# Mixture-of-experts kernel: the second expert product from two-part float32r operands instead of float32 ones

**Profile.** The page is one execution under the profiler, slowest core; times in us unless marked ns, Lnnn a source line. Parts: engine busy times, 40 slices in busy tenths (PEclk is TensorE's granted clock), DMA queues, the critical chain, the costliest instruction groups (busy, mean ns, idle before and its releaser), DMA issues.

```text
span 1360.4 us, 25046 instructions
## 1 busy us (share of the span) xinstructions
PE 1203.4 (88%) x6900; PEld 887.1 (65%) x6901; DVE 664.3 (49%) x2076; ACT 524.5 (39%) x1005; POOL 410.2 (30%) x328
## 2 busy tenths in 40 slices
PE   5543999999958999999999999999986399999997
PEld 4543999999955445555554555455443399999997
DVE  6662222222224876877777777767742422222221
ACT  4001222222212275666666565656663022222221
POOL 3776444444431000020303030110211334444444
PEclk9999999999988699999999999999988599999999
DMA  9636888888746825453435454554001579888885
GB/s 300 219 106 207 211 213 208 216 209 211 212 96 124 157 48 110 79 136 71 122 67 128 74 110 95 91 129 64 33 23 41 152 215 214 211 210 209 211 210 111
DMA packets 139880, 199.03 MB, mean 146 GB/s; under 512 B 18464, under 2 KB 77856, under 8 KB 139552
## 3 DMA queue, kind: packets, MB, share of 16 engines
q1 hardware_dynamic: 110320, 159.61, 45.1%
q0 software_dynamic: 27456, 36.46, 14.2%
q10 hardware_dynamic: 2032, 2.12, 0.9%
HBM read 136.13 MB, written 63.87 MB: 147 GB/s over the span
## 4 chain that ended last, share of the span: by engine, by line
PE 72%; DVE 9%; ACT 6%; issue 6%; POOL 4%; DMA 1%; ACTq 1%; SPq 0%; POOLq 0%; DVEq 0%
PE ps L592 19%; PE ps L603 18%; PE ps L866 7%; PE ps L830 7%; PE ps L886 6%; PE ps L731 4%; POOL xs_lists L454 4%; DVE mx L855 4%; PE ps L582 2%; ACT probs L873 2%; PE ps L932 2%; PE ps L738 2%; PE ps L357 2%; ACT scratch L717 1%; DVE stats L291 1%
## 5 line engine op out<-in xcount | busy, mean ns | idle before, releaser
L855 DVE TENSOR_REDUCE mx<-ps 128x1 f32<-128x512 f32 x512 | 332.9, 683 | 131.6 <-PE ps L830 130.0
L873 ACT ACTIVATE probs<-ps 128x512 f32<-128x512 f32 x512 | 293.5, 602 | 210.6 <-PE ps L866 203.3
L592 PE MATMUL ps<-xT,scratch 128*128 128x128 f32 x2304 | 283.7, 277 | 0.0
L603 PE MATMUL ps<-w2s,parts 128*128 x1152 | 272.2, 379 | 0.0
L592 PEld LDWEIGHTS ps<-xT,scratch 128*128 128x128 f32 x2304 | 271.8, 194 | 0.1
L635 DVE TENSOR_SCALAR attn<-ps,wrow 128x256 f32<-128x256 f32 x144 | 69.6, 484 | 408.8 <-PE ps L603 268.9
L830 PE MATMUL ps<-kst,qst 128*128 128x512 f32 x512 | 254.6, 506 | 9.9 <-DVE mx L855 6.4
L866 PE MATMUL ps<-qst,kst 128*128 128x512 f32 x512 | 216.9, 426 | 9.3 <-ACT probs L873 6.4
L603 PEld LDWEIGHTS ps<-w2s,parts 128*128 128x128 f32 x1152 | 208.0, 190 | 22.4
L621 ACT ACTIVATE parts<-ps 128x512 f32<-128x512 f32 x144 | 86.0, 597 | 209.1 <-PE ps L592 209.1
L325 POOL TENSOR_TENSOR rstd<-veps,mhalf 128x4 f32<-128x4 f32 x24 | 24.8, 1032 | 460.1 <-DVE veps L300 460.0
(11 more groups left out here) (147 smaller groups left out, 895.7 us busy)
## 6 DMA issues: line engine op xcount, KB each, us to landing
scratch<-in_L_ffn_W SPq DMA_DIRECT2D x144, 512.0 KB, 4.0
parts<-xs_lists SPq DMA_DIRECT2D x144, 130.0 KB, 2.4
qst<-qk_parts SPq DMA_DIRECT2D x96, 128.0 KB, 4.5
kst<-qk_parts SPq DMA_DIRECT2D x90, 128.0 KB, 5.9
qk_parts<-parts SPq DMA_DIRECT2D x28, 256.0 KB
qk_parts<-scratch SPq DMA_DIRECT2D x28, 256.0 KB
x<-in_L_attn_X SPq DMA_DIRECT2D x8, 512.0 KB, 5.4
w2s<-in_L_ffn_W SPq DMA_DIRECT2D x8, 512.0 KB, 6.9
```

What stands on the lines that cost most here:

```text
L592: mm = nc.tensor.matmul(ps[:, 2 + w, j * P:(j + 1) * P], w1_ring[:, (u + 3) % 4, c, j * P:(j + 1) * P], xsT[:, w, c * P:(c + 1) * P], star ...
L603: mm = nc.tensor.matmul(ps[:, 6 + w, 0:D], hidT[:, w, c * P:(c + 1) * P], w2s[:, ds(e, 1), c:c + 1, :].rearrange("p a b f -> p (a b f)"), ...
L855: nc.vector.tensor_reduce(mx[:, U % 2, col:col + 1], ps[:, max_bank(U, s), :], AXX, ALU.max).then_inc(s_red, 1)
L873: nc.scalar.activation(probs[:, (32 * U + s) % PSLOTS, :], ps[:, 4 + s % 2, :], ACT.Exp, scale=LOGIT_SCALE).then_inc(s_exp, 1)
```

**Timings so far.**

- time, median of 3 runs (lowest to highest): 1363.63 us (1361.5 to 1364.37)
- the profiled execution, its own time: 1362.19 us
- its span in the profile: 1360.4 us
- busy over the span: TensorE, VectorE, ScalarE, GpSimd: 88%, 49%, 39%, 30%
- 160 to 220 us (first expert stage): TensorE busy, granted clock, DMA share, GB/s: 60.00 us, 1.00, 0.86, 213
- 375 to 390 us, the same: 15.00 us, 1.00, 0.60, 118
- 390 to 405 us, the same: 3.72 us, 0.71, 0.45, 97
- 1000 to 1060 us, the same: 43.23 us, 0.82, 0.08, 28
- 1060 to 1120 us, the same: 39.80 us, 0.78, 0.71, 201
- 1120 to 1240 us (second expert stage), the same: 120.00 us, 1.00, 0.86, 211
- 1350 to 1360 us, the same: 2.95 us, 0.78, 0.33, 39

**Task.**

```python
def ffn(x, Wg, W1, W2):                 # 4096 tokens, D=256, F=512, E=8 experts, 2 of them per token
    probs = jax.nn.softmax(xt @ Wg, axis=-1)
    topw, topi = jax.lax.top_k(probs, 2)
    combine = ...                       # the two weights of each token, normalised
    h = jax.nn.relu(jnp.einsum('nd,edf->enf', xt, W1))
    y = jnp.einsum('enf,efd->end', h, W2)
    out = jnp.einsum('ne,end->nd', combine, y)
x = x + 0.5 * ffn(layernorm(x), Wg, W1, W2)
x = x + attention(layernorm(x), W_qkv, b_qkv, W_out, b_out)    # 8 batches of 512 tokens, 16 heads of 16
x = x + 0.5 * ffn(layernorm(x), Wg, W1, W2)
```

**Patch.** The output of the relu is split: ScalarE writes relu(h) as float32r (`hidT_h`), VectorE writes what that leaves out, max(h, 0) - `hidT_h`, as float32r (`hidT_l`). W2 is split in the same way, once, during the routing stage; its loads are issued from ScalarE's queue. High and low part of W2 lie side by side, so that one operand of 512 columns spans both: `hidT_h` times both parts fills the two halves of a PSUM bank, `hidT_l` times the high part is added into the first half. VectorE joins the halves while it weights them. The low parts of W2 share their SBUF with two thirds of the k stack: they are stored to DRAM at the start of the first expert stage and loaded again after the last attention scores, and that part of the ones is filled after the first expert stage. The ring of W1 moves to the space of `probs`.

```diff
+    w2l_dram = nc.dram_tensor("w2_low_parts", [P, E, FC, D], F32, kind="Internal").ap()
...
-        scratch = sb("scratch", [P, TPB * (D + DX) + 4 * S])
-        w2s = sb("w2s", [P, E, FC, D])
...
-        kst = sb("kst", [P, 3, HU, S], F32R)
+        scratch = sb("scratch", [P, TPB * (D + DX)])
+        part2 = sb("part2", [P, 4, S], F32R)
+        hidT_h = sb("hidT_h", [P, 2, F], F32R)
+        hidT_l = sb("hidT_l", [P, 2, F], F32R)
+
+
+
+        kw = sb("kw", [P, E * FC * D + 3 * HU * S], F32R)
         qst = sb("qst", [P, 3, PAIRS, S], F32R)
...
-        w1_ring = scratch[:, 0:4 * DC * F].rearrange("p (r c f) -> p r c f", r=4, c=DC)
+        w2_raw = scratch[:, 0:2 * FC * D].rearrange("p (r c d) -> p r c d", r=2, c=FC)
+        kst = kw[:, E * FC * D:].rearrange("p (u g s) -> p u g s", u=3, g=HU)
+        w2hl = kw[:, 0:2 * E * FC * D].rearrange("p (t e c d) -> p t e c d", t=2, e=E, c=FC)
+        w2h, w2l = (kw[:, n * E * FC * D:(n + 1) * E * FC * D].rearrange("p (e c d) -> p e c d", e=E, c=FC)
...
         probs_flat = probs[:].rearrange("p r s -> p (r s)")
+        w1_ring = probs_flat[:, 0:4 * DC * F].rearrange("p (r c f) -> p r c f", r=4, c=DC)
...
-                eng.wait_ge(s_w, 16 * E)
+                eng.wait_ge(s_w2l, E)
+                if q is x1:
+                    eng.wait_ge(s_w2back, 16)
...
-                        ge(eng, q.relu, i - 2)
+                        ge(eng, q.low, i - 2)
...
-                        ge(eng, q.relu, i - 1)
+                        ge(eng, q.low, i - 1)
                         ge(eng, q.ysb, i - 3)
...
                         for c in range(FC):
-                            mm = nc.tensor.matmul(ps[:, 6 + w, 0:D], hidT[:, w, c * P:(c + 1) * P],
-                                                  w2s[:, ds(e, 1), c:c + 1, :].rearrange("p a b f -> p (a b f)"),
+                            if c:
+                                nc.tensor.matmul(ps[:, 6 + w, 0:D], hidT_l[:, w, (c - 1) * P:c * P],
+                                                 w2h[:, ds(e, 1), c - 1:c, :].rearrange("p a b d -> p (a b d)"),
+                                                 start=False, stop=False)
+                            if c == FC - 1:
+                                nc.tensor.matmul(ps[:, 6 + w, 0:D], hidT_l[:, w, c * P:(c + 1) * P],
+                                                 w2h[:, ds(e, 1), c:c + 1, :].rearrange("p a b d -> p (a b d)"),
+                                                 start=False, stop=False)
+                            mm = nc.tensor.matmul(ps[:, 6 + w, :].rearrange("p (t d) -> p t d", t=2),
+                                                  hidT_h[:, w, c * P:(c + 1) * P],
+                                                  w2hl[:, :, ds(e, 1), c:c + 1, :].rearrange("p t a b d -> p t (a b d)"),
                                                   start=(c == 0), stop=(c == FC - 1))
                         mm.then_inc(q.y, 1)
...
+                if q is x0:
+                    eng.wait_ge(s_w2l, E)
+                    eng.dma_start(w2l_dram[:], w2l.bitcast(F32)).then_inc(s_w2put, 16)
...
-                        nc.scalar.activation(hidT[:, w, :], ps[:, 2 + w, :], ACT.Relu).then_inc(q.relu, 1)
+                        nc.scalar.activation(hidT_h[:, w, :], ps[:, 2 + w, :], ACT.Relu).then_inc(q.relu, 1)
...
+                    if live(i, 1):
+                        w = (u + 1) % 2
+                        ge(eng, q.relu, i)
+                        ge(eng, q.y, i - 2)
+                        nc.vector.scalar_tensor_tensor(hidT_l[:, w, :], ps[:, 2 + w, :], 0.0,
+                                                       hidT_h[:, w, :].bitcast(F32), ALU.max, ALU.subtract
+                                                       ).then_inc(q.low, 1)
...
-                        nc.vector.tensor_scalar(ysb[:, v, :], ps[:, 6 + w, 0:D], wrow[:, v:v + 1], None, ALU.mult
-                                                ).then_inc(q.ysb, 1)
+                        nc.vector.tensor_scalar(ysb[:, v, :], ps[:, 6 + w, D:2 * D], wrow[:, v:v + 1], None, ALU.mult
+                                                ).then_inc(q.low_y, 1)
+                        eng.wait_ge(q.low_y, i - 1)
+                        nc.vector.scalar_tensor_tensor(ysb[:, v, :], ps[:, 6 + w, 0:D], wrow[:, v:v + 1], ysb[:, v, :],
+                                                       ALU.mult, ALU.add).then_inc(q.ysb, 1)
...
+        w2_rows = w2.rearrange("e (c p) f -> p e c f", p=P)
+
+        def act_w2_load(eng, e):
+            if e >= 2:
+                eng.wait_ge(s_w2l, e - 1)
+            eng.dma_start(w2_raw[:, e % 2], w2_rows[:, e]).then_inc(s_w[e % 2], 16)
+
+        def act_k_ones(eng, first, last):
+            for par in range(2):
+                row = 64 * par + 3 * DH
+                nc.scalar.copy(
+                    kst[:, first:last].rearrange("p u (g r) s -> p r (u g) s", r=2)[:, par],
+                    ident[:, row:row + 1].unsqueeze(2).broadcast_to([P, (last - first) * PAIRS, S])).then_inc(s_kones, 1)
+
+        def act_w2_high(eng, e):
+            eng.wait_ge(s_w[e % 2], 16 * (e // 2 + 1))
+            nc.scalar.copy(w2h[:, e], w2_raw[:, e % 2]).then_inc(s_w2h, 1)
+
+        def dve_w2_low(eng, e):
+            eng.wait_ge(s_w2h, e + 1)
+            nc.vector.tensor_tensor(w2l[:, e], w2_raw[:, e % 2], w2h[:, e].bitcast(F32), ALU.subtract
+                                    ).then_inc(s_w2l, 1)
+
...
                          (lambda: all_sent(eng, r0, ahead - 4)) if ahead >= 4 else None)
+            dve_w2_low(eng, g)
             if ahead is not None:
                 dve_route0_copy(eng, ahead)
...
                 act_route0_copy(eng, 1)
+            elif g + 1 < E:
+                act_w2_load(eng, g + 1)
+            act_w2_high(eng, g)
             if g + 2 < B:
                 act_route0_copy(eng, g + 2)
...
                 if g >= 3:
                     rows_in(g)
-                eng.dma_start(w2s[:, g:g + 1], w2_rows[:, g:g + 1]).then_inc(s_w, 16)
                 residual(g)
...
-            eng.wait_ge(s_kones, 2)
+            eng.wait_ge(s_kones, 4)
             sp_first(eng)
             for U in UNITS:
                 sp_unit(eng, U)
             all_sent(eng, r1, B - 2)
+            eng.wait_ge(s_sc, 32 * NU)
+            eng.dma_start(w2l.bitcast(F32), w2l_dram[:]).then_inc(s_w2back, 16)
             sp_result(eng, B - 1)
...
             eng.wait_ge(s_const, 3)
-            for par in range(2):
-                row = 64 * par + 3 * DH
-                nc.scalar.copy(
-                    kst[:].rearrange("p u (g r) s -> p r (u g) s", r=2)[:, par],
-                    ident[:, row:row + 1].unsqueeze(2).broadcast_to([P, 3 * PAIRS, S])).then_inc(s_kones, 1)
+            act_k_ones(eng, 2, 3)
+            for e in range(2):
+                act_w2_load(eng, e)
             act_route0_copy(eng, 0)
             for g in range(B):
...
+            eng.wait_ge(x0.y, TILES)
+            eng.wait_ge(s_w2put, 16)
+            act_k_ones(eng, 0, 2)
             act_first(eng)
```

More of the change, by code:

```diff
@@ L102, in macaron_kernel @@
         flat = parts[:].bitcast(F32)
-        w1_ring = scratch[:, 0:4 * DC * F].rearrange("p (r c f) -> p r c f", r=4, c=DC)
+        w2_raw = scratch[:, 0:2 * FC * D].rearrange("p (r c d) -> p r c d", r=2, c=FC)
+        kst = kw[:, E * FC * D:].rearrange("p (u g s) -> p u g s", u=3, g=HU)
+        w2hl = kw[:, 0:2 * E * FC * D].rearrange("p (t e c d) -> p t e c d", t=2, e=E, c=FC)
+        w2h, w2l = (kw[:, n * E * FC * D:(n + 1) * E * FC * D].rearrange("p (e c d) -> p e c d", e=E, c=FC)
+                    for n in range(2))
         xn_n = scratch[:, 0:TPB * D].rearrange("p (i d) -> p i d", d=D)
         xn_r = scratch[:, TPB * D:TPB * (D + DX)].rearrange("p (i d) -> p i d", d=DX)
-        part2 = scratch[:, TPB * (D + DX):TPB * (D + DX) + 4 * S].rearrange("p (n s) -> p n s", n=4).bitcast(F32R)
         xn_p = flat[:, 0:TPB * DX].rearrange("p (i d) -> p i d", d=DX)
@@ L115, in macaron_kernel @@
         xs = flat[:, 0:4 * DX].rearrange("p (r d) -> p r d", r=4)
-        hidT = flat[:, 4 * DX:4 * DX + 2 * F].rearrange("p (r d) -> p r d", r=2)
         attn_flat = attn[:].rearrange("p a q n -> p (a q n)")
@@ L180, in macaron_kernel @@
         s_x1_put = [sem(f"x_copied_to_sum{n}") for n in range(3)]
-        s_w = sem("ffn_weights_loaded")
+        s_w = [sem(f"w2_loaded_{w}") for w in ("even", "odd")]
+        s_w2h = sem("w2_high_made")
+        s_w2l = sem("w2_low_made")
+        s_w2put = sem("w2_low_stored")
+        s_w2back = sem("w2_low_reloaded")
         s_wg = sem("gate_weights_loaded")
@@ L236, in __init__ @@
                 self.relu = sem(n + "_hidden_relu")
+                self.low = sem(n + "_hidden_low_made")
+                self.low_y = sem(n + "_w2_low_part_weighted")
                 self.y = sem(n + "_y_made")
@@ L1358, in _ @@
         def _(eng):
-            w2_rows = w2.rearrange("e (c p) f -> p e c f", p=P)
```

**After the run.** The kernel now needs 1.5% less time.

| | before | after |
|---|---|---|
| time, median (lowest to highest), 4 runs each | 1362.57 us (1360.52 to 1364.37) | 1342.59 us (1339.16 to 1347.09) |
| ratio to before, with its 95% interval | | 0.985 (0.983 to 0.987) |
| the profiled execution, its own time | 1362.19 us | 1347.09 us |
| its span in the profile | 1360.4 us | 1345.3 us |

A forecast was written before the change was run, and what follows sets the result against it. The prediction took TensorE to set the pace in both expert stages. From 1363.6 us it took 48 for the second product, added back 14 for adds, queues and store, and took 4 at the start: 1326 us, between 1304 and 1350.

The forecast's parts named there:

- the cheaper second product: Both expert stages: second product takes 1.40 us, before 1.73; 0.33 us less a tile, 48 us in all.
- two indirect adds under way: Expert stages: add pace hardly below 3.14 us; with fuller queues and store, 10 and 4 us of gain lost.
- The start: Routing, before the first expert stage: 7 us gained on ScalarE's fill, 3 us given back by VectorE's splits.
- the fill of the ones: Start, ScalarE: 10.52 us on the chain of waits, a third stays, so 7 us are gained.
- the splits on VectorE: Start: eight splits of W2, about 1 us each, give back 3 us.
- The store: Start of first expert stage: W2's low parts, 4.2 MB, 20 us at 211 GB/s, compete with W1's loads for queues.
- VectorE's new work: Expert stages, per tile: about 0.6 + 0.6 us, fitting beside VectorE's existing 1.1 us.
- The late fill of the ones: After the first expert stage: runs while the adds land, with no time charged.
- the slower outcome, 1375 us: Expert stages: transfers and adds set the pace, TensorE stalls, its clock falls, split's preparation is added; slower had chance 0.08.

**Why the prediction was half right.**

The forecast was 1326 us (1304 to 1350), faster; measured were 1342.59 us. The direction and the range held, but the gain was 20 us where 36.6 were forecast. Step by step:

- **The main cause of the gain: the cheaper second product.** The forecast took 1.40 us for it in place of 1.73, from float32r products in the attention (0.23 us for 512 columns, 0.12 for 256). It measured 1.50, as the first product of a tile takes 0.31 us, and the tile as a whole fell from 3.73 to 3.42 us, where 3.40 was forecast. 144 tiles at 0.31 us are 44.6 us; 48 were forecast. These 44.6 us are the main cause of the outcome; the gain of 20 us is what the losses below left of them. TensorE's two stages became 18.6 + 21.3 = 39.9 us shorter, so only some 5 us were lost inside them. This step held.
- **Why only half of it reached the end: the adds.** The forecast saw that two indirect adds under way can hardly go faster than one in 3.14 us, and allowed 14 us for this, the fuller queues and the store together, all inside the stages. The size was off and so was the place. The 3.14 us is half the distance of two starts, 6.28 us, read as the time to landing (that add landed 4.9 us after its issue). It happened to come near the measured average between changes of expert, 3.2 us, and by it alone the adds would have kept up with a tile of 3.42 us. Missing were the seven changes of expert in each stage, where an add waits for all adds of earlier experts: in the first stage 6.1 us from start to start. With them the adds came 3.5 us apart on average, and no closer than 3.44 us when TensorE was relieved. TensorE hardly waits for them (2.6 us in the first stage); they fall behind it, and the stage ends when they have caught up: 9.2 and 8.4 us after TensorE's end where it had been 2.2 and 2.1. That took 7.2 + 6.3 = 13.5 us. The run with four adds under way shows it: it took 1329.95 us, 12.6 us less than the changed kernel, with the last add 4.4 us behind and 7.9 of the 13.5 us won back; the same edit in the kernel before made it 5.5 us slower and lengthened the same two stretches by 4.6 us. And without the four products of 256 columns, about 0.48 us a tile or 69 us in all, the changed kernel gained only 3.8 us. What the order between experts costs by itself wasn't run.
- **The start, which was the step that failed.** The forecast gave -7 us for the fill of the ones, which stood with 10.52 us on the chain of waits, and +3 us for the splits on VectorE: -4 us. Measured was +8.3 us up to the first transposition. The fill fell by 6.8 us, but VectorE has the statistics of the batches ahead until 16.4 us in both kernels and reads the first logits behind them (at 16.40 us in place of 17.32), so that the first scatter came 0.9 us earlier, and nothing of that lasted. The splits, allowed for with about 1 us each on VectorE, took 1.22 us there and cost more on GpSimd: seven of the scatters beside them took 1.32 to 2.12 us in place of 0.96, some 6 us more in all, and the last scatter ended 2.7 us later. That this delay is the splits' is read from the trace; no run was made without them. Then the scatters landed late beside the 4 MB store, and the first load of the stage, which waits for them, went out 7.8 us behind the last scatter in place of 2.3; without the store it was 2.3 us again.
- **The store.** The forecast charged it, 20 us of transfer, within the 10 us that it took off the first stage. Without it the first transposition, the last product and the last add came 5.6, 5.8 and 5.4 us earlier. Issued in steps 4 to 7 it let the stage start 6.0 us earlier and end no earlier (383.9 us): rows of the lists came late (3.9 us), and the adds fell further behind, so that VectorE stood for them and TensorE waited 2.4 us longer for the low part of the hidden layer. So it costs about 5.5 us, at the start of the stage as well as in these steps.
- **What was to be free was nearly so.** VectorE's new work was taken as 0.6 + 0.6 us a tile and measured 0.69 us and a second pass of 0.48 us; VectorE had room for it. But it put VectorE between ScalarE and TensorE: where VectorE stood up to 3.48 us for an add's landing, TensorE waited for the low part of the hidden layer, three times in the first stage, 2.6 us in all. The late fill of the ones ran beside the adds and moved nothing (12.8 us from the last add to the attention, before 12.6). TensorE kept its full clock (granted 1.00 in both stages' middle), so the slower outcome, 1375 us, had no ground.

In sum, by the profiled executions and without the attention: 44.6 us from the product, less 5 us lost in the stages, 13.5 us at their ends and 8.3 us at the start, 18 us. The medians differ by 20 us; the profiled execution of after was the slowest of its four, and the attention's own scatter of some 8 us between profiled executions, whose cause stays open, is larger than that rest.

**What to carry to other kernels.**

When the engine that sets the pace is made faster, compute the pace of what follows it with all its drains, here the changes of expert, and not its best case: a follower that is only slightly too slow hardly stalls the leader (2.6 us in the first stage here), it ends later, and the bill comes at the end of each stage. A piece on the chain of waits is worth only its distance to the next chain, here 0.9 us of 6.8. And a transfer of megabytes that is issued "at the start of a stage" makes late what is still to land for that stage's first load.

**What the hardware showed beside that.**

- VectorE can hold GpSimd up. The split of W2 on VectorE reads two operands from SBUF for 1.22 us; the scatter that GpSimd issued beside it took 2.11 or 2.12 us in four of the eight batches, 1.76 and 1.32 us in the first two and 1.67 us in the seventh; most others took 0.96 us. Only beside the eighth split no scatter was longer (0.96 us), though one had started 0.10 us before it; why is open. The Trainium skill, "SBUF — State Buffer", section "Who interferes with whom", says that a VectorE instruction with two SBUF inputs contends with a GpSimd instruction that reads SBUF, and that the port pair which they share is an exclusive lock. In seven of the eight batches the trace agrees: 0.96 us and the length of the split make 2.18 us, 2.11 were measured, and the scatters that overlap a split for less than its length are longer by less. The passes of the expert stages, which read one operand from PSUM, leave the adds' issue at 1.55 us.
- The 4 MB store took 14.9 us to landing, and small transfers beside it pay: the rows of a list, 130 KB, kept TensorE waiting for 1.46 and 2.42 us when the store was put into the stage.
